# Decoder layer: the mask written into the score banks by ScalarE, and steps of the pass reordered

**Profile.** The page is one execution under the profiler, slowest core; times in us unless marked ns, Lnnn a source line. Parts: engine busy times, 40 slices in busy tenths (PEclk is TensorE's granted clock), DMA queues, the critical chain, the costliest instruction groups (busy, mean ns, idle before and its releaser), DMA issues. The chain is left out here.

```text
span 1897.8 us, 41605 instructions
## 1 busy us (share of the span) xinstructions
PE 1572.4 (83%) x12341; PEld 1375.2 (72%) x12466; DVE 1459.4 (77%) x3491; ACT 950.4 (50%) x2607; POOL 1065.6 (56%) x1467
## 2 busy tenths in 40 slices
PE   5899999999999999999999999711349999999950
PEld 4788888888888888888888888610238887888850
DVE  4588888888888888888888878668938787777735
ACT  2556656665665665666566566300224444333416
POOL 4555555655555565565555563300047888888733
PEclk8899999999999999999999999955669999999985
DMA  5433333343333333243333332010034554445428
GB/s 178 119 86 118 110 108 103 112 112 91 119 107 108 103 112 117 89 126 107 98 115 111 108 98 80 30 36 0 1 98 133 138 123 126 131 112 137 106 36 341
DMA packets 152993, 203.22 MB, mean 107 GB/s; under 512 B 27936, under 2 KB 130208, under 8 KB 147184
## 3 DMA queue, kind: packets, MB, share of 16 engines
q1 hardware_dynamic: 136880, 176.88, 29.6%
q0 software_dynamic: 14336, 17.35, 5.3%
q10 hardware_dynamic: 1728, 8.39, 1.1%
HBM read 134.28 MB, written 68.26 MB: 107 GB/s over the span
## 5 line engine op out<-in xcount | busy, mean ns | idle before, releaser
L929 ACT ACTIVATE probs_a<-bank,nmax 128x128 f32<-128x128 f32 x1024 | 297.1, 400 | 11.8 <-DVE nmax L1159 10.8
L1910 PE MATMUL cbank<-xeT,w 128*128 128x512 f32 x768 | 197.4, 416 | 31.1 <-ACT h_full L1964 25.8
L1964 ACT ACTIVATE h_full<-cbank,b 128x512 f32<-128x512 f32 x128 | 88.1, 688 | 237.4 <-PE cbank L1910 181.0
L1910 PEld LDWEIGHTS cbank<-xeT,w 128*128 128x128 f32 x768 | 151.4, 200 | 72.3 <-ACT h_full L1964 31.4
L1159 DVE TENSOR_REDUCE nmax<-bank 128x4 f32<-128x512 f32 x256 | 174.3, 681 | 13.3 <-PE bank L622 12.9
L1927 PE MATMUL cbank<-w,h 128*128 128x256 f32 x1536 | 183.8, 280 | 0.6 <-DVE h L2008 0.6
L1927 PEld LDWEIGHTS cbank<-w,h 128*128 128x128 f32 x1536 | 180.7, 188 | 1.8 <-DVE h L2008 1.0
L637 PE MATMUL bank<-ident,probs_a 128*128 128x128 f32 x1024 | 154.7, 274 | 0.3 <-DVE probs_T L1168 0.2
L622 PE MATMUL bank<-kstack,qstack 128*128 128x256 f32 x512 | 150.9, 376 | 1.4 <-ACT probs_a L929 1.4
L637 PEld LDWEIGHTS bank<-ident,probs_a 128*128 128x128 f32 x1024 | 122.3, 142 | 10.1 <-issue 0.6
L1862 POOL DMA_INDIRECT x_rows<-y,scatter_rows x64 | 107.6, 1681 | 18.0 <-issue 18.0
(11 more groups left out here) (267 smaller groups left out, 4484.4 us busy)
## 6 DMA issues: line engine op xcount, KB each, us to landing
qk_halves<-qkT SPq DMA_DIRECT2D x64, 512.0 KB, 2.7
w_raw<-in_w SPq DMA_DIRECT2D x32, 1024.0 KB, 4.9
qstack<-qk_halves SPq DMA_DIRECT2D x192, 128.0 KB, 2.9
kstack<-qk_halves SPq DMA_DIRECT2D x384, 64.0 KB, 2.8
normed_rows<-row SPq DMA_DIRECT2D x64, 136.0 KB, 1.8
xT_raw<-in_xT SPq DMA_DIRECT2D x64, 128.0 KB, 2.4
xb<-in_x SPq DMA_DIRECT2D x32, 256.0 KB, 2.7
cT_raw<-in_cT SPq DMA_DIRECT2D x32, 256.0 KB, 3.0
```

What stands on the lines that cost most here:

```text
L929: last = act.activation(probs_a[:, t, h], bank[t % 2][:, h * T:(h + 1) * T], ACT.Exp, bias=nmax[:, UNITS * j + t, h:h + 1])
L1910: last = pe.matmul(bank[m % 2][:], w1[:, k, a, c, m * P:(m + 1) * P], xeT[:, b, c, :], start=(s == 0 and c == 0), stop=(s == 2 and c == DC ...
L1964: act.activation(h_full[:, m % 2], bank[m % 2][:], ACT.Gelu, bias=b1[:, k, m:m + 1]).then_inc(gelu_ready, 1)
```

**Timings so far.**

- time, median of 3 runs: 1895.81 us (1894.02 to 1898.46)
- the profiled execution: its time, its span: 1899.69 us, 1897.8 us
- busy over the whole span: PE, PEld, DVE, ACT, POOL: 1572.4, 1375.2, 1459.4, 950.4, 1065.6 us
- busy in 400 to 1000 us: PE, PEld, DVE, ACT, POOL: 572.86, 502.07, 500.25, 376.24, 352.47 us, granted clock 1.00
- busy in 1200 to 1270 us: PE, DVE: 28.37, 43.03 us of 70
- waits in 400 to 1000 us: PE for DVE (L779), PE for ACT (L798): 22.1 us (16 times), 5.3 us (17 times)
- one pass, from the gate's product at 702.97 us to the next at 739.57 us: 36.60 us
- mean of one in 400 to 1000 us: DVE norm L1213, ACT copy L939: 916 ns, 641 ns

**Computes.**

```python
x = layernorm(x + attention(x))          # 16 heads of 16 features, rope, causal mask
x = layernorm(x + cross(x, ctx))         # attention both ways between x and ctx, a gate mixes the two
x = layernorm(x + experts(x))            # 16 experts, each takes its best 512 of the 8192 tokens

def attention(x):
    q, k, v = rope(heads(x @ Wq.T + bq)), rope(heads(x @ Wk.T + bk)), heads(x @ Wv.T + bv)
    s = (einsum("bhtd,bhsd->bhts", q, k) + causal_mask) / sqrt(16)
    return einsum("bhts,bhsd->bhtd", softmax(s), v) @ Wo.T + bo

def cross(x, c):
    a = softmax((x @ Wq_c.T) @ (c @ Wk_s.T).T / 16) @ (c @ Wv_s.T)     # biases left out here
    b = softmax((c @ Wq_s.T) @ (x @ Wk_c.T).T / 16) @ (x @ Wv_c.T)
    g = sigmoid(concat(a, b) @ Wg.T + bg)
    return g * a + (1 - g) * b

def experts(x):
    xn = x / rms(x) * norm_weight
    logits = xn @ Wr.T + br                                            # the router
    ...
```

**Patch.**

- The mask is no longer added by a matmul of TensorE. ScalarE writes it (128x512, from bf16) into the score bank, after the exponentials have read it and, in odd units, after the copy of the transposed probabilities. TensorE then adds both products of queries and keys to what lies in the bank. Only the first two units still use the matmul.
- The values are weighed for two units at a time, in even units; `probs_T` has four buffers where it had two.
- The cross values of batch 1 and the transposes of the router's rows come ahead of the cross scores of batch 0; the transposes of q and k come ahead of the cross weighing. VectorE's order follows.
- The first layer norm is applied by ScalarE (scale and bias) instead of VectorE, which makes only the shift.
- The router's small steps on VectorE handle both batches in one instruction each.
- `mixed` shares memory with other tiles.

```diff
         xprobs_T = sb("xprobs_T", [P, 2, 2, T])
-        mixed = sb("mixed", [P, 2, 2, D])
         mixedT = sb("mixedT", [P, 2, 2, 2 * DC, T], F32R)
...
                     need(pe, v_ready, G * g)
-                    need(pe, lg_step, G * (g - 3))
+                    need(pe, lg_step, g - 3)
                 else:
...
 
-                need(pe, probs_ready, u - 1)
+                if isinstance(u, int) and u < 2:
+                    pe.matmul(bank[t % 2][:], ident_bf[:], mask[:].rearrange("p h k -> p (h k)"), start=True, stop=True)
+                else:
+                    need(pe, mask_written, u - 1)
                 if t == 0:
                     need(pe, stacked[j], 16 * STACK_PARTS * (g + 1))
-                pe.matmul(bank[t % 2][:], ident_bf[:], mask[:].rearrange("p h k -> p (h k)"), start=True, stop=False)
                 last = None
                 for k in range(2):
                     tile = 2 * t + k
                     last = pe.matmul(bank[t % 2][:, k * 2 * T:(k + 1) * 2 * T], qstack[:, j, tile, :],
-                                     kstack[:, j, :, tile, :], start=False, stop=(k == 1))
+                                     kstack[:, j, :, tile, :], start=False, stop=True, skip_group_check=True)
                 last.then_inc(scores_ready, 1)
...
 
-            def weigh_values(g, j, t):
-                if not exists(g):
-                    return
-                n = G * g + j
-                if t == 0:
+            def weigh_values(g, j, half):
+                if not exists(g):
+                    return
+                n = G * g + j
+                if half == 0:
                     need(pe, v_ready, n + 1)
 
                     need(pe, pre1_ready, n - 1)
-                need(pe, (probsT_even, probsT_odd)[t % 2], UNITS // 2 * n + t // 2 + 1)
-                last = None
-                for h in range(HU):
-                    last = pe.matmul(bank[3 + j][2 * HD * h:2 * HD * (h + 1), t * T:(t + 1) * T], v_aug[:, j, HU * t + h, :],
-                                     probs_T[:, t % 2, h], start=True, stop=True)
+                need(pe, probsT_even, UNITS // 2 * n + half + 1)
+                need(pe, probsT_odd, UNITS // 2 * n + half + 1)
+                last = None
+                for t in (2 * half, 2 * half + 1):
+                    for h in range(HU):
+                        last = pe.matmul(bank[3 + j][2 * HD * h:2 * HD * (h + 1), t * T:(t + 1) * T], v_aug[:, j, HU * t + h, :],
+                                         probs_T[:, t, h], start=True, stop=True)
                 last.then_inc(av_done, 1)
...
                     scores(*unit(i, s + 2))
-                    weigh_values(*unit(i, s - 1))
+                    if s % 2 == 0:
+                        g, j, t = unit(i, s - 1)
+                        weigh_values(g, j, t // 2)
                     if s == 0:
-                        cross_scores(i - 2, 0)
                         cross_values(i - 2, 1, 0)
                         for j in range(G):
                             transpose_xn(i - 3, j)
+                        cross_scores(i - 2, 0)
                     if s == 1:
...
                         transpose_heads(i - 1, 1)
+                        transpose_qk(i + 1, 0)
                         cross_weigh(i - 2, 0)
-                        transpose_qk(i + 1, 0)
                     if s == 3:
...
 
+            def mask_in(g, j, t):
+
+                if not exists(g):
+                    return
+                u = UNITS * (G * g + j) + t
+                if isinstance(u, int) and u < 2:
+                    return
+                need(act, probs_ready, u - 1)
+                act.activation(bank[t % 2][:], mask[:].rearrange("p h k -> p (h k)"), ACT.Copy).then_inc(mask_written, 1)
+
             def probs_out(g, j, t):
                 if not exists(g):
                     return
                 u = UNITS * (G * g + j) + t
-                need(act, av_done, u - 1)
+                need(act, av_done, 2 * (G * g + j) + t // 2 - 1)
                 need(act, probsT_done, u + 1)
-                act.activation(probs_T[:, 1].rearrange("p h t -> p (h t)"), bank[2][:], ACT.Copy).then_inc(probsT_odd, 1)
+                act.activation(probs_T[:, t].rearrange("p h t -> p (h t)"), bank[2][:], ACT.Copy).then_inc(probsT_odd, 1)
 
...
                 act.activation(headsT[:, j, 0].rearrange("p c t -> p (c t)"), bank[3 + j][:, 0:D], ACT.Copy).then_inc(headsT_high, 1)
+
+            def norm1(g, j):
+                if not exists(g):
+                    return
+                n = G * g + j
+
+                need(act, kept, g)
+                need(act, x1T_done, g)
+                need(act, shift1_ready, n + 1)
+                act.activation(x1[:, j], pre1[:, j], ACT.Identity, scale=rstd1[:, j], bias=shift1[:, j]).then_inc(x1_ready, 1)
 
...
                         cross_probs_out(i - 2, 0)
+                        norm1(i - 1, 0)
                     if s == 3:
...
                         probs_out(*unit(i, s))
+                    mask_in(*unit(i, s + 3))
                     if s == 0:
...
                         mixed_out(i - 2, 1)
+                        norm1(i - 1, 1)
                     if s == 5:
...
                 u = UNITS * (G * g + j) + t
-                need(dve, av_done, u - 1)
+                need(dve, av_done, 2 * (G * g + j) + t // 2 - 1)
                 need(dve, probsT_done, u + 1)
-                dve.tensor_copy(probs_T[:, 0].rearrange("p h t -> p (h t)"), bank[2][:]).then_inc(probsT_even, 1)
+                dve.tensor_copy(probs_T[:, t].rearrange("p h t -> p (h t)"), bank[2][:]).then_inc(probsT_even, 1)
 
...
                 dve.bn_stats(stats[:, 0], pre1[:, j]).then_inc(stats1, 1)
-                need(dve, rstd1_ready, n - 1)
+                need(dve, shift1_ready, n - 1)
                 need(dve, stats1, n + 1)
                 hold_dve(dve)
                 dve.bn_aggr(mv1[:, j], stats[:, 0]).then_inc(var1_ready, 1)
 
-            def norm1(g, j):
-                if not exists(g):
-                    return
-                n = G * g + j
-
-                need(dve, kept, g)
-                need(dve, x1T_done, g)
-                need(dve, rstd1_ready, n + 1)
-                dve.tensor_scalar(x1[:, j], pre1[:, j], mv1[:, j, 0:1], rstd1[:, j], ALU.subtract, ALU.mult).then_inc(x1_ready, 1)
+            def shift(g, j):
+                if not exists(g):
+                    return
+                n = G * g + j
+                need(dve, x1_ready, n - 1)
+                need(dve, rstd1_made, n + 1)
+                dve.scalar_tensor_tensor(shift1[:, j], mv1[:, j, 0:1], -1.0, rstd1[:, j], ALU.mult, ALU.mult).then_inc(shift1_ready, 1)
 
...
 
-            def router_maximum(g, j):
-                if not exists(g):
-                    return
-                n = G * g + j
-                need(dve, lexp_ready, n - 1)
+            def router_maximum(g):
+                if not exists(g):
+                    return
+                both = [P, G, E]
+                need(dve, lexp_ready, G * g)
                 need(dve, lgT_done, g)
                 need(dve, lg_done, G * (g + 1))
-                dve.tensor_tensor(lg[:, j], bank[5][:, D + j * E:D + (j + 1) * E], br[:], ALU.add).then_inc(lg_step, 1)
-                need(dve, lg_step, n + 1)
-                dve.tensor_reduce(out=lmax[:, j], in_=lg[:, j], axis=AX_X, op=ALU.max, negate=True).then_inc(lmax_ready, 1)
-
-            def router_probs(g, j):
-                if not exists(g):
-                    return
-                n = G * g + j
-                need(dve, lexp_ready, n + 1)
-                dve.reciprocal(lrec[:, j], lsum[:, j]).then_inc(lrec_ready, 1)
-                need(dve, lrec_ready, n + 1)
-                dve.tensor_scalar(row[:, j, D:ROW], lexp[:, j], lrec[:, j], None, ALU.mult)
-                dve.tensor_scalar(probs[:, bass.ts(n, 1), :].rearrange("p o e -> p (o e)"), lexp[:, j], lrec[:, j], None, ALU.mult).then_inc(row_ready, 1)
+                dve.tensor_tensor(lg[:], bank[5][:, D:D + G * E].rearrange("p (j e) -> p j e", j=G), br[:].unsqueeze(1).to_broadcast(both),
+                                  ALU.add).then_inc(lg_step, 1)
+                need(dve, lg_step, g + 1)
+                dve.tensor_reduce(out=lmax[:], in_=lg[:], axis=AX_X, op=ALU.max, negate=True).then_inc(lmax_ready, 1)
+
+            def router_probs(g):
+                if not exists(g):
+                    return
+                both = [P, G, E]
+                need(dve, lexp_ready, G * (g + 1))
+                dve.reciprocal(lrec[:], lsum[:]).then_inc(lrec_ready, 1)
+                need(dve, lrec_ready, g + 1)
+                dve.tensor_tensor(row[:, :, D:ROW], lexp[:], lrec[:].to_broadcast(both), ALU.mult)
+                dve.tensor_tensor(probs[:, bass.ts(g, G), :], lexp[:], lrec[:].to_broadcast(both), ALU.mult).then_inc(row_ready, 1)
 
...
                     if s == 0:
```

(37 more changed lines are left out.)

**After the run.** The edit hardly moved the run time (-0.40%).

| | kernel before | changed kernel |
|---|---|---|
| time, median of 6 runs | 1894.91 us (1889.22 to 1898.46) | 1887.06 us (1884.43 to 1889.06) |
| ratio, 95% interval | | 0.9960 (0.9942 to 0.9979) |
| the profiled execution: its time, its span | 1899.69, 1897.8 us | 1885.25, 1883.4 us |
| experts begin (first transpose on TensorE) | 1407.68 us | 1398.84 us |
| one pass, median in 400 to 1000 us | 36.63 us | 36.32 us |

The change is worth about 8 us, not 80. A pass is measured from one low half of x1T on VectorE to the next; the busy times per pass are the busy time of the stretch, divided by 600 and multiplied by the pass. TensorE has 2.1 us a pass less to do, and the pass is 0.3 us shorter: the rest came back as waiting. This is the page of the changed kernel.

What follows compares the result with a forecast made beforehand. TensorE was taken to bound the attention stage: 2.2 us (mask) and 1.5 us (waits filled) made 3.7 us a pass, less 0.5 and 0.7 us on ScalarE's account left 2.5, or 80 us: 1,816 us, range 1,785 to 1,862.

Steps and rivals of the forecast that it cites:

- TensorE bounds the stage, so every microsecond taken off it counts: Attention stage, some 1,200 of 1,896 us: TensorE, busy 572.9 of 600 us, is the bound; at most 3.7 us a pass won.
- The mask matmul is some 0.28 us, 2.2 us a pass: Ahead of the score products on TensorE: dropping the mask's matmul, eight times a pass, saves 2.2 us a pass.
- The new order fills both waits, 1.5 us a pass, 48 us: TensorE's waits of 1.42 us ahead of cross scores and 0.31 us ahead of cross weighing get filled: 1.5 us a pass.
- ScalarE's load grows to 28.5 to 29 us a pass: ScalarE in attention: eight mask writes and two norms raise its busy time from 23.0 to 28.5 to 29 us a pass.
- Its slack is uneven: 0.5 us lost at the exponentials of unit 3, 0.7 us elsewhere: ScalarE's norm and mask write around unit 3's exponentials make TensorE wait about 0.5 us; 0.7 us for other steps and evacuations.
- VectorE gets lighter and doesn't bind: VectorE in attention: it loses work, above all its two norms of 0.92 us, so it does not bind.
- Slower only if no mask write is hidden: ScalarE's 256 mask writes at 0.65 us, none hidden: 166 us against 118 won, about 1,944 us; chance of slower 0.07.

**Why the prediction was wrong.**

The direction was right and the size was not: 80 us were forecast, about 8 were measured (1894.91 to 1887.06 us, ratio 0.996). **The main cause: writing the mask on ScalarE made the kernel slower, not faster. It was to win 2.2 us a pass on TensorE; with the mask put back on TensorE and all else as changed, the kernel took 1869.29 us (ratio 0.983 to the kernel before, against 0.996). So the mask part lost 15 to 25 us of the 40 that the new order had won, and the other parts of the change lost 7 to 16 more.**

- *TensorE bounds the stage, so every microsecond taken off it counts.* This step failed. TensorE was busy 573 of 600 us, but once a pass it waited 1.42 us for VectorE, and that wait was a link of a loop: TensorE from one copy of the projected q and k (qkb) to the next, then ScalarE and VectorE up to the low half of x1T, then 12.8 us of VectorE back to TensorE. Work that TensorE drops outside its own part of the loop lengthens its waits instead. With the mask on ScalarE it did 32.9 us a pass, and waited 3.4; with the mask back on it, 34.3 and 1.4.
- *The mask matmul is some 0.28 us, 2.2 us a pass.* Somewhat too large: from the transposes ahead of the scores to the next group it is 0.98 us with the matmul (706.23 to 707.21 us with the mask back on TensorE) and 0.77 without (718.25 to 719.02 in the changed kernel), so 0.21 us, 1.7 us a pass. But the size hardly mattered: the term, some 70 us of the sum, paid nothing. With the mask on neither engine the kernel took 1870.43 us, as with the mask on TensorE: in the changed kernel these matmuls are free.
- *The new order fills both waits, 1.5 us a pass, 48 us.* Nearly right. Alone on the kernel before it took the pass from 36.63 to 35.37 us, 1.26 us, and the kernel to 1853.54 us, ratio 0.979 (0.976 to 0.982). It is the only part that was seen to pay.
- *ScalarE's load grows to 28.5 to 29 us a pass.* Right: 28.1 us. A mask write took 0.62 us, as its copy does. The Trainium skill ("ScalarE: Activation LUTs", What ACT_TABLE_LOAD costs) has 186 ns plus 0.833 ns an element for an ACTIVATE with immediate scale and bias, 613 ns for 512 elements; the trace agrees with 616 ns.
- *Its slack is uneven: 0.5 us lost at the exponentials of unit 3, 0.7 us elsewhere.* Looked for in the wrong place. TensorE never waited for probabilities or for a mask. The loss came through ScalarE's order: its copy of x1T stands behind the second norm and one mask write, VectorE's wait for that copy grew from 0.5 to 2.0 us, and VectorE then made TensorE wait 1.1 us for the gate and 1.1 us for qkb. That was shown by moving this one write of eight to behind the copy: ratio 0.989, 0.7% better, with the same work on every engine. The pass came to 35.98 us, as with no mask at all, so the other seven writes cost nothing that the pass shows. (TensorE's wait of 0.8 us for GpSimd's rope stayed.)
- *VectorE gets lighter and doesn't bind.* Lighter, by 2.2 us a pass (30.5 to 28.3), but it binds for a third of the pass, the 12.5 us from x1T to the first qkb, and by order, not by load. And the norm's move saved it little: the norm took 916 ns, and the shift of a single column that took its place 745 ns.
- *Slower only if no mask write is hidden.* The mask part alone on the kernel before made it slower, 1936.89 us, ratio 1.020, without TensorE waiting at a single mask. About half of that is 0.6 us more a pass at full clock (37.2 to 37.3 us, was 36.6); most of the rest came where TensorE's clock fell behind a longer wait, in passes of 38.5 to 39.6 us. The prediction had no term for the clock; in the changed kernel the granted clock between 400 and 1000 us was 1.00, as before, so there it cost nothing.

The sum by the steady pass: 36.63 us before, 1.26 less by the new order, 0.47 more by the norm on ScalarE, the paired values and the router in one, 0.48 more by the mask part, 36.32 us. Over 32 passes that is 40 us won, 15 and 15 lost. By the ratios it is 2.1% won, 0.4% and 1.3% lost; the intervals of the two ratios behind the 0.4% overlap, while the two passes, 35.37 and 35.84 us, are clearly apart. The parts don't simply add: the mask part costs 0.6 us a pass on the kernel before, and more where the clock falls.

Which of the three other parts costs the 0.47 us wasn't tried. The trace points to the norm: with the mask on TensorE ScalarE still waits 1.7 us a pass for the shift (28.3 us in 400 to 1000), and the copy that VectorE waits for stands 3.0 us behind the start of that norm in every pass.

**What to carry to other kernels.**

A wait of the busiest engine, however short, says that another chain sets that place: follow it back once round the pass, cut the pass at its hand-overs, and count only savings and costs that lie in the cut where they fall. Fill such waits first by reordering, which loads no one; before a helper engine gets more work, look in its queue for the instruction that somebody waits for, and for the engine's own last wait ahead of it. Work put between the two costs its whole length (one write of eight here); work ahead of that wait can be free, and work behind the instruction too, unless its own reader comes soon. Parts of a change that can be undone one by one should be timed one by one: here the order alone beat the whole by 1.7%.

**What the runs showed of the hardware.**

- Behind waits of nearly 2 us TensorE's clock fell in some passes and stayed in others. With the mask part alone on the kernel before, TensorE stood 1.92 to 1.97 us ahead of the cross scores 15 times between 400 and 1000 us, and the clock fell behind six of these waits. Behind the one that ended at 737.41 us the granted clock of the stretches of 2 us was 0.73, 0.50 and 0.91, that is, down to 1.2 GHz and back to 2.4; four transposes took 1.06 us there instead of 0.60. With two mask writes moved it waited 1.88 to 1.90 us in each of 16 passes and the clock fell in nine: those took 38.0 to 38.2 us, the others 36.6 to 37.0, so a fall cost some 1.3 us. In the kernel before, 14 waits of 1.41 to 1.52 us left it at 1.00. The Trainium skill ("TensorE: Matmul & The Clock Gate", Part 1) says that the default state is throttled and activity releases the throttle; the rows agree, as the clock fell behind idle time and came back while TensorE worked. So a longer wait can cost more than its own length, and the same wait doesn't always cost the same.
- Short instructions of VectorE aren't short everywhere. The same norm over 256 elements took 916 ns at its place for the first layer norm and 409 ns for the second. The shift of one column at the first place took 745 ns in the mean, 0.45 to 0.48 us for one batch and 0.85 to 1.15 us for the other. Its end is tied to GpSimd:

```profile
730.43 1.32 POOL L463 TENSOR_TENSOR by_cos<-qkb,rope_cos 128x512 f32<-128x512 f32 x1
...
730.92 0.85 DVE L1245 SCALAR_TENSOR_TENSOR shift<-mv,rstd 128x1 f32<-128x1 f32 x1
```

The rope product ends at 731.75 us and the shift at 731.77. All 33 shifts between 400 and 1000 us in the changed kernel began during such a product and ended 0.01 to 0.03 us after it, and the 33 norms at this place in the kernel before ended 0.13 to 0.16 us after an instruction of GpSimd. By these times the shift lasts until GpSimd's instruction ends. No kernel was run with the two moved apart.
